# Wait order changed in a fused encoder and attention kernel, with half of the last score tiles' masking moved to VectorE

## The diff under test

- `encT` (transposes of the encoder's output) is split: blocks 0 to 2, then the merge `Mv(1, 0)`, then block 3.
- In the loop over the pairs of heads, `turn_back(c - 1)` moves from between the two query products to behind them, directly ahead of `score(c)`.
- VectorE's reading of the last query tile is cut into two halves, and the score product starts after the first half; its second half of tiles waits for the other.
- `spread(1, 1)` moves from behind the last query product of pair 2 to behind the first key product of pair 3.
- Of the last pair's score tiles, those with `x == 1` are added, masked and summed by VectorE alone; GpSimd does `x == 0`.
- The store of the last weight sums (`added_up(9)`) is queued four weight loads later.
- In the last steps, the fifth matmul of each `post` (bias times norm) and the ScalarE copies that prepare it (`diag`) are gone; VectorE scales by the norm and adds the bias in one operation from PSUM to SBUF, and the statistics read that. The order of `pos`, `norml`, `square` and `out` changes, and the stores are queued by SyncE instead of ScalarE.

```diff
@@ -72,7 +72,7 @@
 
 def front():
 
-    steps = [("enc",), ("Mv", 0, 0), ("Mv", 0, 1), ("zv",), ("encT",), ("Mv", 1, 0), ("Mv", 1, 1), ("V", 0)]
+    steps = [("enc",), ("Mv", 0, 0), ("Mv", 0, 1), ("zv",), ("encT", 0, 1, 2), ("Mv", 1, 0), ("encT", 3), ("Mv", 1, 1), ("V", 0)]
     for n in (2, 3):
         steps += [("Mv", 0, n), ("Mv", 1, n), ("V", n - 1)]
     steps += [("V", 3)]
@@ -80,15 +80,14 @@
         merges = [("M", t, e, n) for e in range(2) for n in range(N)]
         steps += [("z", t), merges[0], ("zsum", t)] + merges[1:]
     for c in range(C):
-        if c:
-            steps += [("score", c - 1)]
         steps += [("qk", c, 0, 0), ("qk", c, 0, 1)]
         if c:
             steps += [("turn", c - 1)]
-        steps += [("qk", c, 1, 0)]
+        steps += [("qk", c, 1, 0), ("qk", c, 1, 1)]
         if c:
             steps += [("turn_back", c - 1)]
-        steps += [("qk", c, 1, 1)]
+        if c < C - 1:
+            steps += [("score", c)]
     steps += [("score", C - 1), ("mix", 0), ("turn", C - 1), ("mix", 1), ("turn_back", C - 1), ("mix", 2), ("mix", 3)]
     return steps
 
@@ -133,10 +132,10 @@
     last = BT - 1
     steps += [("meas", 0), ("evac", 0), ("meas", 1), ("evac", 1), ("adds", 0), ("adds", 1), ("supT", u), ("cosines", u + 1), ("squares", 0), ("squares", 1),
               ("meas", 2), ("evac", 2), ("super", u + 1), ("supT", u + 1), ("form", last, 0), ("form", last, 1), ("square", 0), ("square", 1), ("amp", 0), ("combine", 2),
-              ("amp", 1), ("square", 2), ("meas", last), ("moments", u + 1), ("norm", last), *(("diag", b) for b in range(BT)), ("amp", 2)]
-    steps += [("evac", last), ("post", 0), ("pos", 0), ("square", last), ("post", 1), ("norml", 0), ("amp", last), ("pos", 1), ("out", 0), ("post", 2),
-              ("norml", 1), ("pos", 2), ("norml", 2)]
-    return steps + [("post", last), ("out", 1), ("out", 2), ("pos", last), ("norml", last), ("out", last)]
+              ("amp", 1), ("square", 2), ("meas", last), ("moments", u + 1), ("norm", last), ("amp", 2)]
+    steps += [("evac", last), ("post", 0), ("square", last), ("pos", 0), ("post", 1), ("amp", last), ("norml", 0), ("pos", 1), ("norml", 1), ("post", 2),
+              ("pos", 2), ("out", 0), ("out", 1)]
+    return steps + [("post", last), ("pos", last), ("norml", 2), ("out", 2), ("norml", last), ("out", last)]
 
 
 def projections(bt):
@@ -154,7 +153,7 @@
     if s == "enc":
         return [(("enc", b), "enc_sum", 1) for b in range(BT)]
     if s == "encT":
-        return [(("encT", b), "gelu_ready", 4) for b in range(BT)]
+        return [(("encT", b), "gelu_ready", 4) for b in a]
     if s == "Mv":
         return [(("Mv", *a, hb), "mv_lo_ready", 1) for hb in range(KH)]
     if s == "zv":
@@ -169,7 +168,7 @@
         return [(("V", *a, bt, e), "v_ready", 1) for bt in range(BT) for e in range(2)]
     if s == "qk":
         c, t, part = a
-        return [(("qk", c, t, n, e), "qk_by_dve" if e else "qk_by_act", 1 if e else 1 + t)
+        return [(("qk", c, t, n, e), "qk_by_dve" if e else "qk_by_act", 1 + ((t, n) == (1, N - 1)) if e else 1 + t)
                 for n in (2 * part, 2 * part + 1) for e in range(2)]
     if s == "score":
         return [(("score", *a, gq, x), "sq_ready", 1) for gq in range(GQ) for x in range(2)]
@@ -193,7 +192,7 @@
     if s == "supT":
         return [(("supT", *a), "st_ready", 1)]
     if s == "post":
-        return [(("post", *a), "post_m", 1)]
+        return [(("post", *a), "post_sum", 1)]
     return []
 
 
@@ -287,7 +286,7 @@
         msk = sb("msk", [P, TB + 40])
         stc = sb("stc", [P, BT * 16])
         two = sb("two", [P, 1])
-        small = sb("small", [P, 88])
+        small = sb("small", [P, 84])
         rnorm = sb("rnorm", [P, BT])
 
 
@@ -350,8 +349,6 @@
 
         X = [R3[:, 0:2048], R3[:, 2048:4096], R3[:, 8192:10240], R3[:, 10240:12288]]
         prow = R3[:, 6144:7680].rearrange("p (j f) -> p j f", j=3)
-
-        nd = R3[:, 7680:8192].rearrange("p (u b) -> p u b", u=BT)
         Ms = [ring[:, 2048 * j:2048 * (j + 1)].rearrange("p (k o) -> p k o", k=KD) for j in (0, 1, 2)]
         Wp = R3[:, 4096:6144].rearrange("p (k o) -> p k o", k=KD)
 
@@ -424,6 +421,13 @@
 
         def merged(i):
             return hls[i % 3].rearrange("p (s f) -> p s f", s=2)
+
+
+        def by_pool(c, x):
+            return c < C - 1 or x == 0
+
+        def masked_count(c, gq, x):
+            return 2 * sum(by_pool(d, y) for d in range(c + 1) for g in range(GQ) for y in range(2) if (d, g, y) <= (c, gq, x))
 
 
         SUP_PR, SUP_FIRST, SUP_ALL = 9, 11, 21
@@ -600,7 +604,7 @@
                 if n == WSLOTS + 2:
                     added_up(8)
                     to_add(9)
-                if n == WSLOTS + 5:
+                if n == WSLOTS + 9:
                     added_up(9)
                 if n == 2:
                     last_out(sp)
@@ -620,6 +624,10 @@
                 sp.dma_start(Ms[j].rearrange("p k o -> p (k o)"), dwd[j, 4] if j < 2 else mr).then_inc(sem(f"in_m{j}"), 16)
             sp.dma_start(Wp.rearrange("p k o -> p (k o)"), wp).then_inc(sem("in_wp"), 16)
             sp.dma_start(prow, rows[0:1, 512:2048].rearrange("o (j f) -> o j f", j=3).to_broadcast([P, 3, 512])).then_inc(sem("in_post"), 16)
+            for bt in range(BT):
+                sp.wait_ge(sem("gelu_out"), bt + 1)
+                sp.dma_start(out[bt * P:(bt + 1) * P, :], X[bt][:, 1536:2048]).then_inc(sem("outs"), 16)
+            sp.wait_ge(sem("outs"), 16 * BT)
 
         @block.tensor
         def _(pe):
@@ -658,7 +666,7 @@
                                                w1s[:, e, k, :], start=k == 0, stop=k == KH - 1)
                         mm.then_inc(sem("tile_full"), 1)
                 if s == "encT":
-                    for b in range(BT):
+                    for b in a:
                         key = ("encT", b)
                         begin(key)
                         pe.wait_ge(sem("hn_ready"), 2 * (b + 1))
@@ -750,8 +758,12 @@
 
                     by_act = emptied[number[("qk", c, 1, N - 1, 0)]][1]
                     pe.wait_ge(sem("qk_by_act"), by_act - 1)
-                    read_of(pe, ("qk", c, 1, N - 1, 1))
+                    by_dve = emptied[number[("qk", c, 1, N - 1, 1)]][1]
+                    pe.wait_ge(sem("qk_by_dve"), by_dve - 1)
                     for gq in range(GQ):
+                        if gq == GQ // 2:
+
+                            pe.wait_ge(sem("qk_by_dve"), by_dve)
                         for x in range(2):
                             begin(("score", c, gq, x))
                         for g in range(GB):
@@ -864,11 +876,8 @@
                     pe.wait_ge(sem("amp_ready"), bt + 1)
                     begin(key)
                     for k in range(KD):
-                        pe.matmul(bank(key), X[bt][:, 1024 + k * P:1024 + (k + 1) * P], Wp[:, k, :], start=k == 0, stop=False)
-
-                    pe.wait_ge(sem("in_post"), 16)
-                    pe.wait_ge(sem("diag_norm"), bt + 1)
-                    pe.matmul(bank(key), nd[:, bt], prow[:, 0], start=False, stop=True).then_inc(sem("tile_full"), 1)
+                        mm = pe.matmul(bank(key), X[bt][:, 1024 + k * P:1024 + (k + 1) * P], Wp[:, k, :], start=k == 0, stop=k == KD - 1)
+                    mm.then_inc(sem("tile_full"), 1)
 
         @block.scalar
         def _(act):
@@ -924,9 +933,10 @@
                                                ).then_inc(sem("gelu_ready"), 1)
                         act.wait_ge(sem("gelu_ready"), 4 * (b + 1))
                         act.activation(hT[:, 0, :, :, b * P:(b + 1) * P], gl[:, b, :].rearrange("p (e k b) -> p e k b", e=2, k=KH), ACT.Copy).then_inc(sem("h_hi_ready"), 1)
-                    act.wait_ge(sem("h_ready"), BT)
-                    act.wait_ge(sem("z_out1"), 16)
-                    act.dma_start(vb[:, 1], zd[1:2].to_broadcast([P, N, 512])).then_inc(sem("in_vb1"), 16)
+                    if BT - 1 in a:
+                        act.wait_ge(sem("h_ready"), BT)
+                        act.wait_ge(sem("z_out1"), 16)
+                        act.dma_start(vb[:, 1], zd[1:2].to_broadcast([P, N, 512])).then_inc(sem("in_vb1"), 16)
                 if s == "Mv" and a not in MV_DVE:
                     e, n = a
                     if n >= 2:
@@ -1099,13 +1109,6 @@
                     (bt,) = a
                     act.wait_ge(sem("norm_x"), bt + 1)
                     act.activation(small[:, 4 + bt:5 + bt], small[:, bt:bt + 1], ACT.Abs_reciprocal_sqrt).then_inc(sem("norm_a"), 1)
-                if s == "diag":
-                    (bt,) = a
-                    if bt == 0:
-
-                        full(act, ("attn", BT - 1, KD - 1, 1))
-                    act.wait_ge(sem("norm_ready"), bt + 1)
-                    act.activation(nd[:, bt], idn[:], ACT.Copy, scale=small[:, 84 + bt:85 + bt]).then_inc(sem("diag_norm"), 1)
                 if s == "square":
                     (bt,) = a
```

(35 more changed lines are left out.)

## The computation

```python
sr, si = enc(er_...), enc(ei_...)                  # two encoders: linear, norm, gelu, linear
qr, qi, kr, ki, vr, vi = heads(sr @ Wq_r.T + bq_r), ...
ar = einsum('bhnd,bhmd->bhnm', qr, kr) + einsum('bhnd,bhmd->bhnm', qi, ki)
ai = einsum('bhnd,bhmd->bhnm', qi, kr) - einsum('bhnd,bhmd->bhnm', qr, ki)
w = softmax(sqrt(ar ** 2 + ai ** 2 + 1e-08) * HD ** -0.5)
out_r, out_i = einsum('bhnm,bhmd->bhnd', w, vr), einsum('bhnm,bhmd->bhnd', w, vi)
attn_r, attn_i = out_r @ Wo_r.T + bo_r, out_i @ Wo_i.T + bo_i
R, I = ...                                         # complex product of attn with int_W, per part
f = cos(phase between parts i and j) * strength
sup_r, sup_i = einsum('bijd,bjd->bd', f, R), einsum('bijd,bjd->bd', f, I)
norm = sqrt(sum(sup_r ** 2 + sup_i ** 2) + 1e-08)
mr, mi = ...                                       # complex product of sup / norm with meas_M
amp = sqrt(mr ** 2 + mi ** 2)
out = gelu(layernorm(amp @ post_W.T + post_b, post_g, post_be))
```

## Where the time went without the edit

| what | value |
|---|---|
| time before, median of 3 runs (range) | 696.27 us (694.75 to 697.75) |
| profiled execution: its own time / span | 697.11 us / 695.3 us |
| TensorE (PE) busy | 667.4 us, 96% of the span |
| VectorE (DVE) busy | 441.5 us, 64% |
| ScalarE (ACT) busy | 264.4 us, 38% |
| GpSimd (POOL) busy | 137.5 us, 20% |
| granted TensorE clock, mean | 0.99 |
| chain that ended last | PE 81%, DVE 8%, POOL 4%, ACT 2%, issue 2%, DMA 1% |

### Profiler output for the unedited kernel

How to read it: one execution, slowest core, us unless ns; L and a number is a source line. 1 busy time by engine, 2 the same in 40 slices (tenths; PEclk the granted TensorE clock), 3 DMA queues, 4 the chain that set the end, 5 groups by cost and what they waited for, 6 DMA issues and landing times.

```text
span 695.3 us, 10503 instructions
## 1 busy us (share of the span) xinstructions
PE 667.4 (96%) x4424; PEld 560.4 (81%) x4424; DVE 441.5 (64%) x614; ACT 264.4 (38%) x369; POOL 137.5 (20%) x94
## 2 busy tenths in 40 slices
PE   7899999999999999999899989999999999999994
PEld 6588887887887878778888878888888888899861
DVE  4963343454113374756680469986999899699876
ACT  3551020211225465554652242534244363323435
POOL 1532031123216858554320000000000000000000
PEclk9999999999999999999999999999999999999998
DMA  7456326572013218692125992096018304880001
GB/s 273 161 221 225 122 121 234 206 267 81 1 63 120 62 67 210 147 218 90 57 76 235 265 377 84 17 342 246 0 54 304 127 1 133 304 335 1 1 1 61
DMA packets 20991, 102.70 MB, mean 148 GB/s; under 512 B 2496, under 2 KB 2752, under 8 KB 14032
## 3 DMA queue, kind: packets, MB, share of 16 engines
q1 hardware_dynamic: 17472, 89.95, 38.3%
q10 hardware_dynamic: 3472, 12.08, 4.4%
HBM read 79.98 MB, written 22.04 MB: 147 GB/s over the span
## 4 chain that ended last, share of the span: by engine, by line
PE 81%; DVE 8%; POOL 4%; ACT 2%; issue 2%; DMA 1%; SPq 0%; ACTq 0%; DVEq 0%
PE bank L634 46%; PE bank L827 24%; PE bank L850 6%; PE bank L765 3%; POOL sq L1541 2%; POOL sq L1538 2%; DVE R L1208 1%; DMA ring<-in_wv 1%; DVE R L1351 1%; DVE R L1170 1%; DVE R_split L1355 1%; PE bank L711 1%; DVE R L1286 0%; PE bank L859 0%; PE bank L867 0%
## 5 line engine op out<-in xcount | busy, mean ns | idle before, releaser
L634 PE MATMUL bank<-R_split 128*128 128x512 f32 x1136 | 273.2, 392 | 1.3 <-DVE R_split L1355 1.0
L634 PEld LDWEIGHTS bank<-R_split 128*128 128x128 f32 x1136 | 213.4, 189 | 48.4 <-issue 2.8
L827 PE MATMUL bank<-R 128*128 128x256 f32 x768 | 168.7, 382 | 2.4 <-issue 2.4
L827 PEld LDWEIGHTS bank<-R 128*128 128x128 f32 x768 | 146.5, 192 | 22.8 <-issue 2.8
L634 PE MATMUL bank<-R_split,ring_split 128*128 128x512 f32 x400 | 103.3, 392 | 0.0
L634 PEld LDWEIGHTS bank<-R_split,ring_split 128*128 128x128 f32 x400 | 74.9, 188 | 15.8 <-issue 0.2
L1518 POOL TENSOR_TENSOR R_split<-ring,R_split 128x1024 fp32r<-128x1024 f32 x17 | 43.5, 2585 | 121.0 <-ACT R_split L897 106.7
L1271 DVE COPY R<-bank 128x512 f32<-128x512 f32 x16 | 11.1, 692 | 62.0 <-PE bank L634 59.7
L850 PE MATMUL bank<-R,ring 128*128 128x128 f32 x384 | 43.4, 275 | 0.8 <-ACT R L1097 0.8
L850 PEld LDWEIGHTS bank<-R,ring 128*128 128x128 f32 x384 | 43.2, 192 | 1.1 <-issue 1.0
L953 ACT ACTIVATE R<-bank 128x512 f32<-128x512 f32 x16 | 9.6, 598 | 79.2 <-PE bank L634 73.1
(11 more groups left out here) (147 smaller groups left out, 751.6 us busy)
## 6 DMA issues: line engine op xcount, KB each, us to landing
R<-weight_sums SPq DMA_DIRECT2D x23, 1024.0 KB, 6.0
R<-in_wint SPq DMA_DIRECT2D x21, 1024.0 KB, 6.0
weight_sums<-R SPq DMA_DIRECT2D x20, 512.0 KB, 3.2
values<-R ACTq DMA_DIRECT2D x16, 512.0 KB, 2.6
R<-values SPq DMA_DIRECT2D x8, 1024.0 KB, 14.7
ring<-in_wv SPq DMA_DIRECT2D x2, 1024.0 KB, 6.6
ring<-in_w2i SPq DMA_DIRECT2D x2, 1024.0 KB, 7.2
ring<-in_wk SPq DMA_DIRECT2D x2, 1024.0 KB, 7.0
```

What stands on the lines that cost most here:

```text
L634: mm = pe.matmul(dst, lhs[x], rhs[y], start=start and n == 0, stop=stop and n == 2)
L827: mm = pe.matmul(bank(key)[:, n * EC:(n + 1) * EC], A[:, q, k, at:at + P], wp_[place][:, n, k, :], start=k == 0 and n == 0, stop=k == KD - ...
```

## Forecast, written ahead of the run

In the front TensorE was taken to run almost without a gap, waiting for VectorE's readings and softmax. Front 1.8, store 0.4 and end 0.3 us sum to 2.5 us gained, so 693.8 us, range 690.5 to 697.2.

## Measured

The kernel now needs 0.58% more time.

The changed kernel takes 702.88 us (median of six, 697.74 to 703.46) against 697.12 us (median of six, 694.75 to 699.82) for the kernel before: ratio 1.0058, 95% interval 1.0031 to 1.0085. The changed kernel is 0.6 to 0.8% slower, where 2.5 us faster was forecast. The profiled execution has a span of 701.2 us against 695.3 us, 5.9 us more.

What follows compares the result with a forecast made beforehand.

Steps and rivals of the forecast that it cites:

- the later store may spare 0.4 us: Store of the last weight sums, queued later: may spare 0.4 us, with no reason given.
- The front: Before the output projection: TensorE gains 3.0 us, gives back 2.0, last sum 0.8 us earlier; 1.8 us gained.
- TensorE's gain: Front: halved reading 1.3 us, `turn_back` waits 1.0 us, its transpose in the gaps 0.7 us; 3.0 us together.
- the halved reading: VectorE's last query tile ahead of the score products: halving frees about 0.33 us four times, 1.3 us.
- the give-back: Pair 3: `spread(1, 1)`, 2.25 us, ahead of softmax and query readings makes TensorE wait some 2 us.
- The sharing of the last score tiles: GpSimd and VectorE share; a pair of tiles takes about 2.8 us against 2.9 to 3.0, last sum 0.8 us earlier.
- The end: Last steps: 3.0 us of added VectorE operations nearly cancel against dropped matmuls and two 1.28 us table loads; 0.3 us gained.
- The named way to the slower side: `spread(1, 1)` costs its full 2.25 us and VectorE's 3.0 us at the end stay on the path; about 699 us.

## Looking back

### Why the prediction was wrong

**The main cause.** One line decided the outcome: the store of the last weight sums was queued four weight loads later, and the forecast gave it a gain of 0.4 us. It cost 8 to 11 us in the measured times, and 7.7 to 8.2 us in the one stretch of the traces where it acts. With that store put back, all else as changed, the kernel took 694.5 us against 697.05 us before (ratio 0.9956); with the store alone moved in the kernel before it took 707.18 us (1.0155). The step that failed is the sentence that the later store may spare 0.4 us. It gave no reason, and it did not ask who waits for the store, nor what SyncE waits for ahead of it. ScalarE waits for the store: its first read of a `supT` tile (the transpose of the superposition) writes where the sums lie, and so may not start until all stores of sums have landed.

**Why four loads were 49 us.** SyncE works through its queue in order, waits included. Between the old and the new place stands its wait for the projections of the second block. The store went out at 453.50 us instead of 404.07 us. Moved by three loads only, just ahead of that wait, it went out at 419.53 us, and the kernel took 695.12 us (0.9965). The Trainium skill, on the page "Trainium Architecture — The Big Picture", section "Inside one NeuronCore", says that each engine has its own instruction stream and that engines meet only through semaphores; the trace agrees, with a store whose sums were computed by 404.8 us and which went out 48.7 us later, 31.8 us of them behind a wait for TensorE that has nothing to do with it.

**How the delay reached TensorE.** ScalarE's read moved from 450.34 to 465.22 us (15.28 us of waiting); ScalarE does its work for the cosines only behind that read, VectorE stood 12.77 us for it, and TensorE stood 4.39 us at the next `supT` transpose, with another 0.6 us just ahead of it. That 0.6 us looks like a second way in which the store costs, though no run separates it: TensorE went on at 467.52 us, just as the weight load issued at 456.59 us had landed, which took 10.8 us beside the store and 6.7 us with the store put back. Together a third of the 15 us arrived at TensorE as waits. But the stand had an after-effect in TensorE's clock (busy time and instructions of TensorE, its weight loads, VectorE, ScalarE and GpSimd, then granted clock, DMA share and GB/s). The changed kernel:

```profile
476.50:499.00 22.50, 22.29 (x97) 19.05 (x96) 18.44 (x24) 8.61 (x10) 0.00 (x0) 0.93 0.28 95
```

The change with the store put back:

```profile
476.50:499.00 22.50, 22.50 (x104) 19.36 (x103) 20.50 (x29) 7.74 (x12) 0.00 (x0) 1.00 0.26 94
```

Behind the stand the granted clock was 0.93 in place of 1.00, that is, part of the stretch at 1.2 GHz instead of 2.4 GHz, and the 96 products there took 22.57 us instead of 20.89 us: 1.7 us more.

**The front: right in kind, with terms that were oversized and partly cancelled.** The forecast was 1.8 us gained; the output projection began 1.3 us earlier. TensorE's gain by the third pair of heads was 2.0 us (that pair's score product at 286.75 instead of 288.73) where 3.0 us had been put: the halved reading took the waits ahead of three score products from 0.89 to between 0.5 and 0.6 us, 0.3 to 0.4 us each as forecast, but three waits were shortened and not four, since VectorE, with the copying of probabilities now ahead of the third pair's softmax and the last query readings, made the last wait longer, 1.55 us. Of the 2.0 us that left 0.8 us (319.44 instead of 320.23), so the give-back was 1.2 us where 2.0 us had been put. The longer last wait is only 0.7 us of it. Another 0.8 us is a wait that the forecast did not name and that stands ahead of the moved copying: at 305.95 us TensorE, now early, waited for the sums of the third pair's score tiles before it could turn them. Against these stands 0.4 us of the last wait of `turn_back`, which is gone.

The sharing of the last score tiles between GpSimd and VectorE was sized well in its loop: 9.93 us from first sum to last instead of 10.86 us, 0.9 us won where 0.8 us was said. But the first of these sums came only 0.35 us earlier (325.61 instead of 325.96), not 0.8 us: GpSimd's first masking took 2.66 us there, against 0.73 us for the later ones, while VectorE copied probabilities (319.96 to 324.99 us). So 0.4 us of TensorE's lead was lost ahead of the loop, and 0.35 + 0.93 is the 1.3 us.

**The end: undersized.** Forecast 0.3 us gained, measured 1.2 us from the first final product to the end. The four added VectorE operations of 0.75 us and the dropped matmuls and table loads (five became three) were named rightly; the sum of the two sides was too low, and these runs do not say by which term.

**The sum without the store.** 2.5 us were forecast in all, 0.4 us of them from the store, so 2.1 us for the rest; the change with the store at its old place takes 2.6 us less by the medians (694.5 against 697.05 us), with an interval of 1.3 to 4.9 us. That the rest agrees so well is in part luck, since the front was put 0.5 us too high and the end 0.9 us too low. The named way to the slower side, lost VectorE time in front and end for about 699 us, was not the one that came.

**What stays open.** TensorE's gap of 2.43 us near 403 us in the trace of before, ahead of a product between parts that begins as a weight load lands (issued at 392.62, landed 12.7 us later), was 3.3 to 4.0 us in all four other traces, with the store moved and with it at its old place. That is about 1 us which these runs do not explain.

### What to carry to other kernels

When a DMA moves in a queue, list every wait between its old and its new place, and the time at which each is satisfied in the trace: the move can delay it to the last of them, whatever the number of places. Then look up who waits for the DMA's completion, above all an engine that will reuse its source, and compare that engine's time with the new landing. Three places later was free here and four cost 8 to 11 us, so a store whose source another engine will reuse belongs ahead of any wait that it does not need.

### What the runs showed of the hardware

The moved store of 1 MB needed 11.7 us from its issue (453.50) to ScalarE's start (465.22), among weight loads and the 2 MB of `R<-last_quarter`. DMA moved 356 GB/s in the stretch 450 to 471 us of the changed kernel, against 324 GB/s before and 344 GB/s with the store put back:

```profile
450.00:471.00 21.00, 20.40 (x95) 17.52 (x93) 8.08 (x13) 4.83 (x7) 0.00 (x0) 1.00 0.99 356
```

In the profile's DMA view the halves of this store took 11.1 us from issue to landing (median of the two), 8.6 us at the old place in the kernel before and 7.7 us with the store moved by three loads. The median over all such stores on the profile's page, 3.2 us, tells nothing of this: among weight loads this store took 2.4 to 3.5 times as long, at its old place too.
